# A four-layer graph network: rows of the norms on ScalarE, edge counts with a column of ones as weights, node factors inside layer 0

## The chip, the cores and the metric

One core of a Trainium2 chip runs the kernel. The metric is the device time of one execution in microseconds (us). The engines are named as in the profile: PE is TensorE, PEld its weight loads, DVE is VectorE, ACT is ScalarE, POOL is GpSimd, SP is SyncE (it only issues DMAs here). Each engine works through its own instructions in order and waits on semaphores for the others.

## The reference

There are 100,000 nodes with 64 features (f32) and 50,000 edges sorted by destination. Four layers follow each other, each of the form x = x + layer(relu(layernorm(x))):

```python
edge_index = jnp.stack([src, dst])
h = jnp.maximum(_layernorm(x, axis=-1), 0.0)
x = x + _L0_gnn_ref(h, L0_gnn_W, L0_gnn_b, edge_index)
...
x = x + _L1_gnn_ref(h, edge_index, edge_attr_32, L1_gnn_We, L1_gnn_be, ...)
x = x + _L2_gnn_ref(h, src, dst, L2_gnn_W, L2_gnn_b)
x = x + _L3_gnn_ref(h, L3_gnn_relation_weight, ..., src, dst, edge_type_16)
```

Layer 0 is a graph convolution: rows of h at the edges' sources are scaled by 1/sqrt(degree) at both ends, summed by destination, multiplied by a 64x64 matrix, then mapped by tanh of the row's length over the length. Layer 1 adds a product of edge attributes to the gathered row, applies relu, sums by destination, runs a two-layer perceptron, a leaky relu and a second layernorm with weights. Layer 2 is the mean over the incoming edges and one matrix. Layer 3 is an attention over 16 relations. The layernorm is (x - mean) / sqrt(var + 1e-5) along the 64 features; the relu behind it stands ahead of every layer.

## The kernel before, in words

**Tiling.** The nodes lie in 28 blocks. A block is 128 partitions by 28 nodes of 64 features, so 128x1792 elements; `NI` is the 28 nodes of a partition, `GROUPS` is 7 and `GW4` is 4, seven groups of four windows of 128 nodes. `rotate` (line 450) writes a stage as a list of parts `(part, lag, steps)`: in turn i every part works on block i - lag, in the order of the list. The first turns and the last ones are unrolled, between them is a hardware loop (`Fori`) whose body is four turns. Each engine has such a list for the same stage, and this order, written by hand, is the order of its queue. Every stage has two branches, `together` and `apart`; which of them runs is decided on the chip from the edges (`even`), and the trace is that of `together`, in which sums by destination are products with zero-one matrices.

**Stages.** norm0 makes the first layernorm and counts the edges of each node. Then come for layers 0 to 2 a stage node0, node1, node2: GpSimd gathers the rows of h at the edges' sources with indirect DMAs (`GR`, line 875, 14 a block), SyncE stores them in edge order and loads windows of 128 edges (`WIN`) back; VectorE makes zero-one matrices (`onehot`, line 2161, 128x512 each, seven a block), TensorE multiplies them with the windows (line 1198) on top of the node's own row (lines 1193, 1195), ScalarE copies the sums out (`t[0]` to `t[3]`, line 1529, tile `TT`), TensorE multiplies by the layer's matrix, VectorE adds the result to x, makes the next layernorm and SyncE stores the new h. The gathers of a layer can begin only when the whole h of the layer before is stored. Layer 3 (the logits, then node3) follows; the change leaves it alone.

**A layernorm of a block**, in all four stages: VectorE sums the rows (`TENSOR_REDUCE`), centres them into `C[s % 2]` in two halves (two buffers of C); ScalarE squares the halves into H (line 1418); VectorE sums the squares (line 1878); ScalarE takes the root (line 1422; in norm0 and node0 a root of its own, lines 1435 and 1484 to 1486); VectorE makes the reciprocal (line 1886) and then one instruction over all 128x1792 elements, `max(C, 0) * 1/std` into H (`relu_scaled`, line 1890). `block_done` lets SyncE store the block.

**norm0** on VectorE, in `norm_beside_products` (line 1955): seven one-hot matrices `o[0]` to `o[6]` of 128x512 (line 1929), a copy of the previous block's counts (`take_counts`), variance of the previous block, with `norm_variance` multiplying it by degree + 1, centring of this block, and last the reciprocal and rows of the previous block. TensorE makes each count as a product of its own: a zero-one matrix of 128x128 is the weights and one column of ones streams through it, 28 a block (line 1061). Between norm0 and the first gather VectorE makes the factors of all nodes (`dinv`, `rdeg`, `ident_eps`; lines 1969 to 1978), with a root by ScalarE in between.

**The lists.** On VectorE `together_parts` (line 2250) is the order of node0 to node2, on ScalarE the function that returns `[t[0], square, ...]` (lines 1590 to 1604), where `window_loads` (first, second, third) are window loads issued from ScalarE's queue. In node1 a second norm (`second_variance`, `second_give`, `root2`) follows the perceptron's, and `h[q]`, `r[q]` are ScalarE's steps of the perceptron. SyncE's list is in `layer_io` (line 730): in node0 and node1 a block is stored one turn later (`last = 2`) than in node2 (`last = 1`).

## Time and profile before

| | |
|---|---|
| time, median of 3 runs | 5053.82 us (5053.63 to 5061.02) |
| the profiled execution's own time | 5059.59 us |
| its span in the profile | 5057.9 us |
| busy: PE / PEld / DVE | 3565.8 us (70%) / 2273.2 us (45%) / 3988.4 us (79%) |
| busy: ACT / POOL | 1131.6 us (22%) / 1945.7 us (38%) |
| mean DMA rate | 140 GB/s |

The profile is one execution. Its span is 1.7 us under that execution's own time, which is 5.8 us over the median. Busy time counts neither the issuing of DMAs nor waits and branches. In the page's parts and in the groups by line, a row names the line of the code, the engine, the operation, the tile written and the tiles read (`out<-in`), shapes, count, then busy time, mean ns of one, and the idle time ahead with what ended it. A row of one line's extent gives the shortest, median and longest duration in ns, then the first and the last start in us. A timeline row gives the start in us, the duration in us, engine, line, operation and tiles; in brackets the wait ahead of it and what released it ("issue": nothing that the profile shows). An "x2" in a timeline row means two adjoining instructions under one start and one total. A windows row gives the window, its length, then busy us (and count) of PE, PEld, DVE, ACT and POOL, the granted TensorE clock as a share of full, the mean share of the DMA engines and GB/s.

### The profile page before, as it was taken

The page shows a single profiled execution, that of the slowest core. Times are in us where ns is not written, and L with a number is a line of the kernel's source. Part 1 is how long each engine was busy: PE and PEld are TensorE (multiplying, and loading weights), DVE is VectorE, ACT ScalarE, POOL GpSimd, SP SyncE. Part 2 cuts the span into 40 slices and gives each one's busy share as a digit, 9 for nine tenths or more (in the row PEclk, how much of TensorE's full clock was granted, in tenths as well). Part 3 has the DMA queues.
Part 4 walks back from the last instruction along what each step waited for, and adds up shares of the span by engine and source line. Part 5 has one row for each costly group of instructions (what it writes and reads, how often), then busy time and mean ns, then how long its engine had stood idle before and what let it go on. Part 6 is the DMA issues. An engine that isn't in the chain of part 4 may idle for free.

```text
span 5057.9 us, 73673 instructions
## 1 busy us (share of the span) xinstructions
PE 3565.8 (70%) x20763; PEld 2273.2 (45%) x20763; DVE 3988.4 (79%) x4144; ACT 1131.6 (22%) x1854; POOL 1945.7 (38%) x2019
## 2 busy tenths in 40 slices
PE   0577736666646888878715555399999999577777
PEld 0577724344324555555514444233333333266666
DVE  2777838888883888878848889699999999757777
ACT  0111103232322333333311122111111111033333
POOL 1000057444207443433037775166666666100000
PEclk9999996666668999889866666699999999789999
DMA  5445458878745555545427777422222222178886
GB/s 104 96 106 111 95 119 214 200 181 202 194 131 134 164 162 157 160 143 173 136 89 210 219 211 221 139 57 57 57 59 64 57 57 67 33 199 215 214 211 168
DMA packets 1242412, 706.18 MB, mean 140 GB/s; under 512 B 1151658, under 2 KB 1156113, under 8 KB 1241893
## 3 DMA queue, kind: packets, MB, share of 16 engines
q1 hardware_dynamic: 1033428, 597.89, 43.2%
q0 software_dynamic: 63568, 72.46, 7.0%
q10 hardware_dynamic: 145152, 33.09, 3.3%
q8 instruction: 72, 1.18, 0.1%
q14 instruction: 192, 1.56, 0.1%
HBM read 432.13 MB, written 279.94 MB: 141 GB/s over the span
## 4 chain that ended last, share of the span: by engine, by line
DVE 45%; PE 19%; issue 19%; DMA 4%; SPq 4%; POOL 3%; ACT 2%; DVEq 2%; ACTq 2%; POOLq 0%
DVE C L2363 10%; PE PS L1198 5%; DVE H L1890 3%; POOL GR L875 3%; DVE X L2195 3%; DVE A L2161 3%; DVE st L1878 3%; DVE C L2210 3%; DMA messages_d<-GR 3%; DVE PS L2204 3%; PE PS L1195 2%; DVE A L2184 2%; DVE A L2181 2%; DVE A L2223 2%; DVE A L1929 2%
## 5 line engine op out<-in xcount | busy, mean ns | idle before, releaser
L875 POOL DMA_INDIRECT GR<-h_odd,ix x1176 | 1141.9, 971 | 1087.7 <-issue 661.8
L875 POOL DMA_INDIRECT GR<-h_even,ix x784 | 775.9, 990 | 1179.2 <-DVEq L2151 712.5
L2363 DVE SCALAR_TENSOR_TENSOR C<-X,relcol,PS 128x896 f32<-128x896 f32 x896 | 962.2, 1140 | 61.0 <-PE PS L1381 29.0
L1381 PE MATMUL PS<-C,WR 128*64 128x512 f32 x3584 | 859.8, 605 | 18.7 <-DVE C L2363 17.0
L2161 DVE TENSOR_TENSOR A<-PS,local 128x512 f32<-128x512 f32 x784 | 530.7, 690 | 289.2 <-PE PS L1198 158.3
L1529 ACT ACTIVATE TT<-PS 128x512 f32<-128x512 f32 x448 | 243.9, 544 | 1314.3 <-PE PS L1198 1178.7
L1198 PE MATMUL PS<-A 128*64 128x128 f32 x3136 | 357.4, 341 | 226.2 <-DVE A L2161 118.2
L1198 PE MATMUL PS<-A,WIN 128*64 128x128 f32 x3136 | 361.6, 343 | 143.7 <-DVE A L2161 119.8
L1381 PEld LDWEIGHTS PS<-C,WR 128*64 128x64 f32 x3584 | 213.2, 135 | 539.2 <-DVE C L2363 393.7
L1061 PE MATMUL PS<-ones,A 128*128 128x1 f32 x1568 | 352.0, 353 | 136.0 <-DVE A L1929 132.5
L1061 PEld LDWEIGHTS PS<-ones,A 128*128 128x128 f32 x1568 | 342.7, 330 | 145.5 <-DVE A L1929 141.8
L1193 PE MATMUL PS<-ident,H 128*128 128x128 f32 x392 | 160.4, 409 | 334.7 <-DVE A L2161 198.7
L1198 PEld LDWEIGHTS PS<-A 128*64 128x64 f32 x3136 | 194.8, 162 | 328.6 <-DVE A L2161 102.5
L1878 DVE TENSOR_REDUCE st<-H 128x14 f32<-128x896 f32 x280 | 290.3, 1078 | 27.0 <-ACT H L1418 18.6
L1198 PEld LDWEIGHTS PS<-A,WIN 128*64 128x64 f32 x3136 | 196.2, 163 | 247.5 <-issue 115.6
L1418 ACT ACTIVATE H<-C 128x896 f32<-128x896 f32 x280 | 257.1, 945 | 223.9 <-DVEq L1870 126.8
L1195 PE MATMUL PS<-nF,H 128*128 128x128 f32 x784 | 197.6, 336 | 133.5 <-DVE A L2161 108.7
L1193 PEld LDWEIGHTS PS<-ident,H 128*128 128x128 f32 x392 | 67.5, 172 | 426.1 <-issue 241.5
L1195 PEld LDWEIGHTS PS<-nF,H 128*128 128x128 f32 x784 | 128.7, 202 | 248.2 <-DVE A L2161 133.5
L2195 DVE TENSOR_TENSOR X<-X,A 128x1792 f32<-128x1792 f32 x112 | 226.1, 2019 | 1.1
L1649 ACT ACTIVATE A<-GR 128x896 f32<-128x896 f32 x112 | 102.7, 943 | 463.3 <-DMA GR<-h_odd,ix 463.3
L1929 DVE TENSOR_TENSOR A<-iota,local 128x512 f32<-128x512 f32 x196 | 130.4, 690 | 90.5 <-PE PS L1061 58.4
(265 smaller groups left out, 5547.7 us busy)
## 6 DMA issues: line engine op xcount, KB each, us to landing
x_stream<-X SPq DMA_DIRECT2D x84, 896.0 KB, 3.8
X<-x_stream SPq DMA_DIRECT2D x84, 896.0 KB
h_even<-H SPq DMA_DIRECT2D x56, 896.0 KB, 5.3
messages_d<-GR SPq DMA_DIRECT2D x112, 448.0 KB, 5.5
h_odd<-H SPq DMA_DIRECT2D x56, 896.0 KB, 5.6
H<-h_odd SPq DMA_DIRECT2D x56, 896.0 KB
X<-in_x SPq DMA_DIRECT2D x54, 896.0 KB
A<-messages_d SPq DMA_DIRECT2D x1064, 32.0 KB
```

Source lines behind the costliest of these rows:

```text
L875: pool.indirect_dma_start(G[s][:, j * D:(j + 1) * D], None, SOURCE[phase], bass.IndirectOffsetOnAxis(ap=ix[s][:, j:j + 1], axis=0)).then_i ...
L1061: ins = nc.tensor.matmul(COUNTS[s][:, at:at + 1], ONEHOT[ONCE[g]][:, t * P:(t + 1) * P], ones[:, 0:1], start=True, stop=True)
L1195: nc.tensor.matmul(to, H[s][:, lo:lo + P], ident_eps[:, 0:P], start=True, stop=False)
L1198: ins = nc.tensor.matmul(to[w * D:(w + 1) * D, :], WIN[s % 2][:, (g * GW4 + t) * D:(g * GW4 + t + 1) * D], ONEHOT[ONCE[g]][:, t * P:(t + 1 ...
L1381: ins = nc.tensor.matmul(to[half * D:(half + 1) * D, :], weights, mask[:, lo:lo + SPLIT], start=r == 0, stop=r == RP - 1 + side)
L1418: nc.scalar.activation(half_of(H[s], half), half_of(C[s % 2], half), ACT.Square).then_inc(squared.sem, 1)
L1529: nc.scalar.activation(TT[:, lo:lo + width], AGG[q % 2][:, 0:width], ACT.Copy).then_inc(z_turned.sem, 1)
L1878: issue(v.tensor_reduce(spread_of(s, 0)[:, lo:hi], rows(H[s])[:, lo:hi, :], AX.X, ALU.add))
L1929: v.tensor_tensor(ONEHOT[ONCE[g]].rearrange("p (t e) -> p t e", e=P), iota[:, :].unsqueeze(1).broadcast_to([P, GW4, P]), spread(at, GW4, P ...
L2161: v.tensor_tensor(ONEHOT[ONCE[g]].rearrange("p (t e) -> p t e", e=P), SIDE[:, 0:P].unsqueeze(1).broadcast_to([P, GW4, P]), spread(at, GW4, P),
L2195: step(v.tensor_tensor(X[s][:, :], X[s][:, :], hidden_rows(s)[:, :], ALU.add))
L2363: v.scalar_tensor_tensor(out=to, in0=kinds, scalar=relcol[:, r:r + 1], in1=(TPS, TPD)[side][:, 0:CW], op0=ALU.is_equal, op1=ALU.mult).then ...
```

## The change

Four edits.

1. *Rows on ScalarE.* In norm0, node0, node1 (its second norm) and node2 VectorE stops at the reciprocal and signals `scale_ready`. ScalarE makes the rows: 28 activations of 128x64 per block, Relu with the node's 1/std as the scale from a column, in four parts `n4[0]` to `n4[3]` of seven, spread over ScalarE's list; the last one signals `block_done`. VectorE's centring now waits until the block two before it has been read out of the same C buffer (`rows_normed`).
2. *Counts.* Column g of `COUNT_ROWS` comes from a product whose weights are a window of `one_column` (zeros with one column of ones) and through which the zero-one matrix of 512 columns streams; seven products add up in one bank. ScalarE copies the bank out (`counts_keep`), TensorE turns it in four transposes (`counts_turn`), VectorE copies it into place. The order of VectorE's norm0 list changes.
3. *Node factors.* They are made in layer 0, inside `tile_indices` at turn 1, behind the indices of the first two blocks, and no longer ahead of the layer.
4. *The store of node2* goes one turn later, and the reciprocal's place in node0's list one place forward.

```diff
-        COUNTS = [MP[0], MP[1], OP[0], OP[1]]
+        COUNTS = [MP[0], MP[1]]
+        COUNT_ROWS = [OP[0], OP[1]]
+        count_rows = [TT[:, 512 * i:512 * (i + 1)] for i in range(2)]
...
-                last = 2 if n < 2 else 1
+                last = 2 if n < 3 else 1
...
+            step(nc.gpsimd.memset(one_column[:, :], 0.0))
+            step(nc.gpsimd.memset(one_column[:, GROUPS:GROUPS + 1], 1.0))
...
-            def counts(k, s, i):
...
-                for g in range(GROUPS):
                     pe.wait_ge(onehot_ready.sem, onehot_ready.value("norm0", k, GROUPS * s + g + 1))
-                    for t in range(GW4):
-                        at = g * GW4 + t
-                        ins = nc.tensor.matmul(COUNTS[s][:, at:at + 1], ONEHOT[ONCE[g]][:, t * P:(t + 1) * P], ones[:, 0:1], start=True, stop=True)
-                    ins.then_inc(onehot_used.sem, 1)
...
+                    nc.tensor.matmul(COUNT_ROWS[s % 2], one_column[:, GROUPS - g:GROUPS - g + P], ONEHOT[ONCE[g]],
+                                     start=g == 0, stop=g == GROUPS - 1).then_inc(onehot_used.sem, 1)
...
+            def counts_turn(k, s, i):
+                pe.wait_ge(counts_kept.sem, counts_kept.value("norm0", k, s + 1))
+                if i is None or i >= 2:
+                    pe.wait_ge(counts_taken.sem, counts_taken.value("norm0", k, s - 1))
+                for t in range(GW4):
+                    ins = nc.tensor.transpose(COUNTS[s % 2][:, t * P:(t + 1) * P], count_rows[s % 2][:, t * P:(t + 1) * P], ident[:, :])
+                ins.then_inc(counts_turned.sem, 1)
...
+                rotate(pe, [c[0], c[1], (counts_turn, 1, 0), *c[2:]])
...
+            def normed_rows(phase, quarter):
+                per = NI // 4
...
+                    act.wait_ge(scale_ready.sem, scale_ready.value(phase, k, s + 1))
+                    for node in range(quarter * per, (quarter + 1) * per):
+                        ins = nc.scalar.activation(H[s][:, node * D:(node + 1) * D], C[s % 2][:, node * D:(node + 1) * D], ACT.Relu,
+                                                   scale=spread_of(s, 0)[:, node:node + 1])
+                    if quarter == 3:
+                        ins.then_inc(block_done.sem, 1)
...
-            rotate(act, [(squares_of("norm0"), 0, 0), (norm0_root, 0, 0)])
+            def counts_keep(k, s, i):
+                act.wait_ge(onehot_used.sem, onehot_used.value("norm0", k, GROUPS * (s + 1)))
+                nc.scalar.activation(count_rows[s % 2], COUNT_ROWS[s % 2][:, :], ACT.Copy).then_inc(counts_kept.sem, 1)
+
+            def norm0_parts(counting):
+                n4 = [(normed_rows("norm0", q), 1, 0) for q in range(4)]
+                return [(squares_of("norm0"), 0, 0), (norm0_root, 1, 0), n4[0], n4[1], *counting, n4[2], n4[3]]
...
-                    return [t[0], square, (u_squares, AHEAD + 1, 0), root, t[1], (lengths, AHEAD + 1, 0), first, t[2], second,
-                            t[3], third]
+                    n4 = [(normed_rows("node0", q), AHEAD + 2, 0) for q in range(4)]
+                    return [t[0], square, (u_squares, AHEAD + 1, 0), root, t[1], (lengths, AHEAD + 1, 0), first, n4[0], n4[1], t[2], second,
+                            n4[2], t[3], third, n4[3]]
...
-                    return [(attribute_tiles, 0, 0), t[0], h[0], root2, t[1], r[0], square, h[1], root, t[2], r[1], h[2], t[3], r[2],
-                            h[3], r[3], square2, (message_tiles, 0, 0)]
+                    n4 = [(normed_rows("node1", q), AHEAD + 2, 0) for q in range(4)]
+                    return [(attribute_tiles, 0, 0), t[0], h[0], root2, t[1], r[0], square, n4[0], h[1], root, n4[1], t[2], r[1], h[2], n4[2],
+                            t[3], r[2], h[3], r[3], n4[3], square2, (message_tiles, 0, 0)]
...
-                    return [t[0], first, t[1], square, second, t[2], root, third, t[3]]
+                    n4 = [(normed_rows("node2", q), AHEAD + 2, 0) for q in range(4)]
+                    return [t[0], n4[0], first, t[1], n4[1], n4[2], square, second, t[2], n4[3], root, third, t[3]]
...
+            def scale_given(phase, k, s, nth):
+
+                dve.wait_ge(std_ready.sem, std_ready.value(phase, k, nth))
+                v.reciprocal(spread_of(s, 0), spread_of(s, 1)).then_inc(scale_ready.sem, 1)
+
+            def rows_normed(phase, k, s, i):
+
+                if i is None or i >= 2:
+                    dve.wait_ge(block_done.sem, block_done.value(phase, k, s - 1))
...
             def take_counts(k, s, i):
-                dve.wait_ge(onehot_used.sem, onehot_used.value("norm0", k, GROUPS * (s + 1)))
-                step(v.tensor_copy(nodes(rdeg, k * 4 + s), COUNTS[s][:, 0:NI]))
+                dve.wait_ge(counts_turned.sem, counts_turned.value("norm0", k, s + 1))
+                step(v.tensor_copy(nodes(rdeg, k * 4 + s).rearrange("p (g t) -> p g t", t=GW4),
+                                   COUNTS[s % 2][:, :].rearrange("p (t g) -> p g t", t=GW4)[:, 0:GROUPS, :]))
...
-                rotate(dve, [o[0], (take_counts, 1, 1), o[1], (norm_variance, 1, VARIANCE_STEPS + 2), o[2], o[3],
-                             (norm_center, 0, CENTER_STEPS), o[4], o[5], (norm0, 1, 2), o[6]], step)
+                rotate(dve, [o[0], o[1], o[2], (norm_center, 0, CENTER_STEPS), (take_counts, 1, 1), (norm_variance, 1, VARIANCE_STEPS + 2),
+                             o[3], o[4], (norm0, 1, 0), o[5], o[6]], step)
...
-            step(v.memset(col[:, 3:4], 0.0))
-            step(v.tensor_scalar(dinv[:, :], rdeg[:, :], 1.0, None, ALU.add))
-            dve.sem_inc(sqrt_in, 1)
-            dve.wait_ge(sqrt_out, 1)
...
+            def node_factors():
+                step(v.memset(col[:, 3:4], 0.0))
+                step(v.tensor_scalar(dinv[:, :], rdeg[:, :], 1.0, None, ALU.add))
+                dve.sem_inc(sqrt_in, 1)
+                dve.wait_ge(sqrt_out, 1)
...
                     dve.sem_inc(ix_ready.sem, 1)
+                    if n == 0 and i == 1:
+                        node_factors()
...
-                    return [o[0], x_sum, o[1], x_center, scaled(0), o[2], var, o[3], (lengths, late, 2), o[4], give, o[5],
+                    return [o[0], x_sum, o[1], x_center, scaled(0), o[2], var, o[3], (lengths, late, 2), give, o[4], o[5],
                             (shortened, late, 4), o[6]]
```

## Rows read from the trace of the kernel before

**Rows 1.** Page, chain of work that ended last, by engine
```profile
DVE 45%; PE 19%; issue 19%; DMA 4%; SPq 4%; POOL 3%; ACT 2%; DVEq 2%; ACTq 2%; POOLq 0%
```

**Rows 2.** Windows of norm0 to node2: busy PE, PEld, DVE, ACT, POOL; clock, DMA, GB/s
```profile
250.00:550.00 300.00, 217.35 (x968) 211.45 (x969) 234.36 (x295) 38.05 (x53) 0.00 (x0) 1.00 0.47 104
...
850.00:1250.00 400.00, 262.29 (x1379) 162.51 (x1379) 334.74 (x323) 123.76 (x170) 195.31 (x205) 0.65 0.78 194
...
1700.00:1860.00 160.00, 132.36 (x798) 89.29 (x796) 138.52 (x121) 58.12 (x104) 67.39 (x66) 0.96 0.57 164
...
2700.00:3100.00 400.00, 225.55 (x1556) 175.75 (x1556) 355.18 (x336) 78.33 (x130) 296.55 (x289) 0.68 0.74 217
```

**Rows 3.** Groups by line and shape, one line's extent, timeline in norm0
```profile
L1061 PE MATMUL PS<-ones,A 128*128 128x1 f32 x1568 | 352.0, 353 | 136.0 <-DVE A L1929 132.5
...
L1381 PE MATMUL PS<-C,WR 128*64 128x512 f32 x3584 | 859.8, 605 | 18.7 <-DVE C L2363 17.0
...
L1865 DVE TENSOR_REDUCE st<-X x28: 2009/2011/2020, 163.6 to 625.0; 128x28 f32<-128x1792 f32 x28
...
433.49 2.07 DVE L1878 TENSOR_REDUCE st<-H 128x14 f32<-128x896 f32 x2
...
436.44 1.29 DVE L1929 TENSOR_TENSOR A<-iota,local 128x512 f32<-128x512 f32 x2 [0.33 <-DVE st L1947]
...
439.70 2.33 DVE L1868 SCALAR_TENSOR_TENSOR C<-st,X 128x896 f32<-128x896 f32 x2
```

**Rows 4.** Timeline of node1, ScalarE with a bias column
```profile
1640.67 0.69 ACT L1537 ACTIVATE HT<-PS,b1c 128x512 f32<-128x512 f32 x1 [2.02 <-PE PS L1231]
...
1641.26 0.31 ACT L1422 ACTIVATE st<-st,lneps 128x28 f32<-128x28 f32 x1
```

**Rows 5.** Timeline at the ends of norm0 and of node0
```profile
639.55 2.02 DVE L1890 SCALAR_TENSOR_TENSOR H<-C,st 128x1792 f32<-128x1792 f32 x1
...
647.64 0.06 DVE L1969 MEMSET col<- 128x1 f32 x1 [6.07 <-issue]
...
660.25 0.29 DVE L1978 TENSOR_SCALAR nF<-ident,eps 128x128 f32<-128x128 f32 x1
...
663.25 0.97 POOL L875 DMA_INDIRECT GR<-h_even,ix  x1 [520.89 <-DVEq L2151]
...
1503.68 2.02 DVE L1890 SCALAR_TENSOR_TENSOR H<-C,PS 128x1792 f32<-128x1792 f32 x1
...
1514.28 0.94 POOL L875 DMA_INDIRECT GR<-h_odd,ix  x1 [183.12 <-issue]
```

**Rows 6.** One line's extent, and timeline of a block in node0
```profile
L2132 DVE TENSOR_REDUCE st<-H x28: 2007/2009/2020, 739.0 to 1486.6; 128x28 f32<-128x1792 f32 x28
...
1021.52 0.23 ACT L1486 ACTIVATE st<-st 128x28 f32<-128x28 f32 x1
...
1023.75 0.32 DVE L2140 RECIPROCAL st<-st 128x28 f32<-128x28 f32 x1
```

**Rows 7.** Timeline of a block in node1, TensorE and ScalarE
```profile
1782.61 1.78 ACT L1418 ACTIVATE H<-C 128x896 f32<-128x896 f32 x2
...
1783.15 0.49 PE L1195 MATMUL PS<-nF,H 128*128 128x128 f32 x2 [1.07 <-DVE A L2161]
...
1785.89 0.69 ACT L1537 ACTIVATE HT<-PS,b1c 128x512 f32<-128x512 f32 x1 [1.50 <-PE PS L1231]
```

**Rows 8.** Timeline of a block in node2, ScalarE and VectorE
```profile
2872.38 0.31 ACT L1422 ACTIVATE st<-st,lneps 128x28 f32<-128x28 f32 x1
...
2874.89 0.38 ACT L1529 ACTIVATE TT<-PS 128x256 f32<-128x256 f32 x1 [2.19 <-PE PS L1198]
...
2877.61 2.01 DVE L2181 TENSOR_TENSOR A<-PS,rdeg 128x1792 f32<-128x1792 f32 x1
...
2898.98 2.01 DVE L2181 TENSOR_TENSOR A<-PS,rdeg 128x1792 f32<-128x1792 f32 x1
```

**Rows 9.** Timeline of VectorE in node1, at a jump back
```profile
2018.58 0.17 DVE L2150 COPY ix<-src_q 128x14 int32 x1 [6.71 <-issue]
```

56 lines of the change are left out of this document (37 added, 19 removed).

## The prediction

> **What bounds the kernel now.** I read the chain that ended last first: VectorE is 45% of it, TensorE 19%, ScalarE 2% [rows 1]. That is a mean over unlike stages, so the windows by stage come next [rows 2]. VectorE is busy 78%, 84%, 87% and 89% in norm0, node0, node1 and node2; ScalarE 13%, 31%, 36% and 20%. The change takes one pass of 2.02 us per block from VectorE in each of the four and gives it to ScalarE as 28 small operations. So the question is in which stage VectorE alone sets the period, and where ScalarE's in-order queue closes a loop with it. The logits and node3 are untouched.
>
> **The price of ScalarE's rows.** 28 activations of 128x64 with a scale read from a column. Two neighbours whose bias is a column: the 512-wide one lasts 0.69 us, the next one starts 0.59 us after it and its 28 columns last 0.31 us [rows 4]. So queued neighbours overlap by 0.10. 36 more elements, at (0.69-0.31)/484 ns each, add 0.03: 0.34 alone, 0.24 queued, 6.7 us a block. Without overlap it would be 0.34 (9.5 us a block). A root over 28 columns without a column operand lasts 0.23 [rows 6], some 0.25 at 64 columns and 0.15 queued (4.2 us), the lower bound. I take 0.24, since both rows carry the same kind of operand.
>
> **norm0.** Before, 27 periods take 461.4 us, 17.1 each [rows 3]. The counts: 28 products of 353 ns, each with a load of a whole matrix ahead of it, become 7 of 512 columns (0.605 each by another 512-column product) [rows 3] and 4 turns of 128. TensorE was busy 72% of norm0 [rows 2], 12.4 us of 17.1; it falls to about 6 and leaves the chain. It idled 136 us there for VectorE's one-hots [rows 3], so it was at most half of the chain. ScalarE gains a copy of 512 columns: 0.6 without a bias column (0.69 with one [rows 4]), 0.5 queued.
> But the edit ties VectorE and ScalarE into a loop. There are two C buffers: in turn b VectorE gives the reciprocal of block b-1, and totals and centring of block b+1 wait until ScalarE has read block b-1 out of the same buffer. Meanwhile VectorE has five one-hots to make and then waits. VectorE's part: totals 2.01 and centring 2.33, 4.4 with gaps; the count copy 0.5 with its gap; variance and the two small operations 2.6, from 433.49 to 436.11, plus 0.3; two one-hots 1.3 plus 0.33; reciprocal 0.3, which starts a little early: 9.8 us. ScalarE's part: 28 x 0.24 + 0.1 + 0.5 = 7.3. Sum 17.1 to 17.3, the period of before. With 0.15 it would be 14.7, with 0.34 20.0. Only the first turn, which has no such wait, gains about 6 us. The last block pays: ScalarE's 6.8 us in place of 2.05, and the last counts have to be turned before its variance, so it is done at about 643.4 instead of 641.6 [rows 5].
> **Factors.** Before, they lie between norm0 and the first gather, 647.6 to 660.6, and the gather starts at 663.25 [rows 5]. After, VectorE makes them when the first two blocks' indices are out, under the first blocks' gathers (14 a block, 0.97 us each [rows 5]); if that cover were gone they would cost 13 us. What is late then is the landing of the last store. One boundary later it takes 1505.7 to 1514.3, 8.6 us from the last row to the first gather [rows 5]; so 643.4 + 8.6 = 652. Norm0 and factors together: **-11 us** (bounds -75 and +75 by the price above).
>
> **node0.** 27 periods take 747.6 us, 27.7 each [rows 6], VectorE in order throughout. The pass of 2.02 goes. The tanh result stands ready at 1021.75, and VectorE wanted it at 1023.75; 2.05 earlier it waits 0.1 to 0.3. ScalarE is busy 31% of 27.7, 8.6 us a block [rows 2], and issues window loads besides, which I put at as much again; with 6.7 more it is at about 24 of 26. It falls behind about 2 us at the block's end and has caught up by the squares of u, because t[3] is still 2 us ahead of the `scaled` that needs it. The new wait on C has a whole block of slack. The store is late by 10 us, in front of SyncE's loads and windows: it has been in order and stays in order. I take 27 x 1.7 = **-45** (bounds -55 and -10). DMA is at 0.78 mean share [rows 2] and would be at 0.84.
>
> **node1.** VectorE's pass lies on the chain: reciprocal, pass, one-hot, TensorE's sums, hidden(1), then ScalarE's root. Without it TensorE begins those sums 1.05 us earlier. ScalarE's h[1] starts at 1785.89 and would be ready at 1784.8, but the squares end at 1784.39 [rows 7] and n4[0] stands behind them: 7 x 0.24 = 1.7, to 1786.1. The gain is eaten: 27 x 0.15 = **+4** (bounds -28, +15).
>
> **node2.** VectorE's period is 21.4 us, 2877.61 to 2898.98, fully packed; it could be 19.4. ScalarE's order is the limit now. Before, it is: turn t[1], squares once the centring is there, second window loads, t[2], root at 2872.38, third loads, t[3] at 2874.89; then come the last products, and VectorE uses them at 2877.61. Of the 2.7 us between, t[3] takes 0.38 and the products, as I estimate, 0.8: 1.5 to spare [rows 8]. After: n4[1] and n4[2] (3.4) come between t[1] and the squares and push them by 1.2; n4[3] adds 1.7 before root and t[3]; t[1] itself is hardly earlier. 1.2 + 1.7 - 0.4 - 1.5 = +1.0: the period is 22.4. 27 x 1.0 = **+27** (bounds -54, if VectorE stays the limit, and +100 at 0.34). The store moved one block later costs nothing more: it must not wait inside the same body, and its landing is over before window loads are due.
>
> **Ends of layers.** In node0, node1 and node2 the last block's rows take 6.8 us after the reciprocal instead of 2.05, and the next layer's gathers wait for their store: 3 x 4.75 = **+14**.
>
> **Loop code.** At the jump back in node1's loop VectorE stands with no releaser for 6.71 us [rows 9]; this happens at all three jumps of its loop, and the period is 9 to 11 us longer there. SyncE stands at the same jumps. In node0 and node2 VectorE doesn't. Counted in the compiled program of before, the bodies are 299 instructions (VectorE, node1) and 494 (SyncE, node1), against 270 and 221 where it runs on. The change makes VectorE's node1 body about 285 and ScalarE's about 420 in node0, 400 in node2 and 310 in node1 (279, 257 and 166 now). I take it that VectorE's three stalls go (3 x 9.5 = **-28**, bounds -28 and 0) and that ScalarE's node0 and node2 loops now stall 6.7 at three jumps each, covered but for 5 us in node0 and 1 in node2 (**+18**, bounds 0 and +40).
> The Trainium skill, Runtime: NRT & Kernel Launch, Instruction fetch mechanics, says that an engine other than TensorE holds two pages of 256 instructions and that a taken branch to outside them stops it for a fetch. By that rule a body of 285 fits from most starting points and one of 420 from few; the stalls in these rows agree with it. It speaks against the change: every row given to ScalarE is also code in its loop.
>
> **Sum.** -11 -45 +4 +27 +14 -28 +18 = -21 us, against the profiled execution's 5059.6 us (span 5057.9). That execution is 0.1% above the median of 5053.8; taken off the median, the forecast is 5033 us.
>
> **Rivals.** *VectorE stays the limit* (0.20): ScalarE catches up in node2 as it does in node0, and its bodies don't stall. For it speaks that ScalarE is 20% busy there; against it, that its order is fixed and t[3] has 1.5 us. Then node2 gives -40 instead of +27 (67 less) and the +18 of its stalls drops out: 5033 - 67 - 18 = 4948.
> *Code fetch decides* (0.20, the slower side): ScalarE's longer bodies stop it at each jump back in node0, node1 and node2 with nothing to cover 6.7 us, and VectorE's node1 stalls stay. 9 x 6.7 = 60 in place of 18, and -28 drops out: 5033 + 42 + 28 = 5103, or 5083 if half of node2's are covered. It makes the kernel slower from about 5 uncovered jumps on (31 us). For it: two engines show the stall; against it: ScalarE mostly waits at a body's end.
> *No overlap of ScalarE's rows* (0.05): 0.34 each, norm0 and node2 +75 each, about 5180; rows 4 speak against it.
> *Gains and losses cancel* (0.17): node1's stalls stay and the rest is as forecast, 5061.
> That the other branch runs is no rival: the one-hot products are in the trace.
>
> **Chances.** The forecast has 0.38, and nearly all of it is faster. With the first rival faster is 0.56; no change (within 0.2%, 10 us, about what a measurement of this kernel can tell) is 0.18; slower 0.26. The range for 8 in 10 goes from 4945, which takes in the first rival's centre, to 5090, which leaves out the worst half of the code rival and the case without overlap; the likeliest case alone is 5010 to 5050.
>
> **What would show it.** norm0's centring waits for ScalarE, period 17.2; ScalarE's new row operations 0.33 each, 0.24 apart; first gather near 652; node0's period near 26; node1's unchanged with h[1] behind n4[0], and no 7 us stall of VectorE; node2's near 22.4 with VectorE waiting for TensorE's results product. A node2 at 19.5 or ScalarE idle without a releaser at jumps would prove me wrong on those terms.

## The result and the profile after

The changed kernel takes 4987.62 us (median of 4 runs, 4979.90 to 4990.57); the kernel before, in the runs beside it, 5054.15 us. The ratio is 0.9863, with a 95% interval of 0.9846 to 0.9880: 66.5 us less, where 21 less was forecast. The profiled execution is the shortest of the four (4979.90 us, span 4978.2) and the one of before was among the longer ones, so the two traces lie 79.7 us apart. From 3188.0 us on (3256.1 before) nothing is changed, and the two still differ by 11.6 us there; in the experiments below the same stretch lasts 1789 to 1804 us. So some ten of the 79.7 us are scatter.

The page of the changed kernel, its busy times and its chain by engine, which answers to [rows 1]:

```profile
PE 3417.4 (69%) x19699; PEld 2006.7 (40%) x19699; DVE 3763.1 (76%) x4032; ACT 1887.5 (38%) x5018; POOL 1941.4 (39%) x2021
...
DVE 36%; PE 24%; issue 16%; ACT 8%; DMA 5%; SPq 4%; POOL 3%; ACTq 3%; DVEq 1%; POOLq 0%
```

ScalarE is now on the chain, and TensorE has a larger share of it than before, though it works less. Where the time went is read from the extents of one line per stage (shortest, median, longest ns; first and last start). Before, for node1 and node2 (norm0 and node0 stand in [rows 3] and [rows 6]):

```profile
L2218 DVE TENSOR_TENSOR A<-C,PS x28: 2020/2020/2022, 1616.4 to 2567.9; 128x1792 f32<-128x1792 f32 x28
...
L2181 DVE TENSOR_TENSOR A<-PS,rdeg x28: 2012/2015/2025, 2662.4 to 3232.2; 128x1792 f32<-128x1792 f32 x28
```

After, norm0, node0, node1, node2:

```profile
L1906 DVE TENSOR_REDUCE st<-X x28: 2014/2020/2021, 164.0 to 662.9; 128x28 f32<-128x1792 f32 x28
...
L2189 DVE TENSOR_REDUCE st<-H x28: 2007/2010/2020, 771.3 to 1466.9; 128x28 f32<-128x1792 f32 x28
...
L2279 DVE TENSOR_TENSOR A<-C,PS x28: 2020/2021/2022, 1600.9 to 2490.4; 128x1792 f32<-128x1792 f32 x28
...
L2240 DVE TENSOR_TENSOR A<-PS,rdeg x28: 2012/2024/2026, 2589.0 to 3159.2; 128x1792 f32<-128x1792 f32 x28
```

| | forecast | 27 periods before | after | difference |
|---|---|---|---|---|
| norm0 | 0, less some 6 at its start | 461.4 | 498.9 | +37.5 |
| start of the first gather (norm0 and factors) | -11 | 663.3 | 694.9 | +31.6 |
| node0 | -45 | 747.6 | 695.6 | -52.0 |
| node1 | +4, and -28 for the stalls | 951.5 | 889.5 | -62.0 |
| node2 | +27, and some +3 for stalls | 569.8 | 570.2 | +0.4 |

Norm0 is the large surprise on one side, node1 and node2 on the other. The timeline of one block of norm0 after:

```profile
399.77 2.24 ACT L1454 ACTIVATE H<-C,st 128x64 f32<-128x64 f32 x9
...
402.13 2.02 DVE L1906 TENSOR_REDUCE st<-X 128x28 f32<-128x1792 f32 x1 [2.01 <-ACT H L1454]
404.18 2.33 DVE L1909 SCALAR_TENSOR_TENSOR C<-st,X 128x896 f32<-128x896 f32 x2
...
410.88 5.37 PE L1066 MATMUL PS<-A,one_column 128*128 128x512 f32 x8 [8.64 <-DVE A L1980]
...
411.70 3.45 ACT L1454 ACTIVATE H<-C,st 128x64 f32<-128x64 f32 x14 [1.58 <-DVE st L1937]
...
416.29 0.60 ACT L1466 ACTIVATE TT<-PS 128x512 f32<-128x512 f32 x1 [1.14 <-PE PS L1066]
416.42 1.90 DVE L1980 TENSOR_TENSOR A<-iota,local 128x512 f32<-128x512 f32 x3 [2.62 <-PE PS L1066]
416.78 3.44 ACT L1454 ACTIVATE H<-C,st 128x64 f32<-128x64 f32 x14
```

Fourteen rows take 3.44 us, 0.246 each: the price of ScalarE's rows was forecast at 0.24 and holds. VectorE's totals wait 2.01 us for ScalarE's rows, as forecast; but it also waits 2.62 us for TensorE, which had been given up as a cause, and ScalarE stands in the middle of its rows, 1.14 us, for the same count products. The waits of that stretch, 250 to 550 us, some 16 blocks (engine, line, waited for; total us, times, longest us):

```profile
DVE A L1980 <- PE PS L1066: 65.2, 32, 3.8
...
DVE st L1906 <- ACT H L1454: 31.9, 16, 2.0
ACT TT L1466 <- PE PS L1066: 27.2, 16, 2.3
```

VectorE waits 4.1 us a block for TensorE, 2.0 for ScalarE, and ScalarE 1.7 for TensorE. The window of the same stretch, which answers to the first of [rows 2]:

```profile
250.00:550.00 300.00, 147.15 (x289) 59.79 (x288) 183.78 (x257) 151.83 (x513) 0.00 (x0) 0.77 0.45 98
```

The granted clock is 0.77, before it was 1.00. Two of the page's groups:

```profile
L1454 ACT ACTIVATE H<-C,st 128x64 f32<-128x64 f32 x3136 | 780.8, 335 | 130.8 <-issue 79.3
...
L1066 PE MATMUL PS<-A,one_column 128*128 128x512 f32 x392 | 253.1, 789 | 269.8 <-DVE A L1980 269.8
```

There are 392 records of count products, 14 a block and not 7: each f32 product of the program is two records. One takes 0.789 us in the mean, not the 0.605 of [rows 3]; neighbours overlap, so they keep TensorE busy for 253.1 over 28, 9.0 us a block.

### The profile page after: what moved, and what is told of

Read it like the earlier page. It is cut to its first block, busy times and chain, and to the rows that moved or that the text cites. A ratio compares the mean times of both kernels' runs of the same rounds, so it can differ in the third digit from the quotient of the medians.

```text
span 4978.2 us, 74375 instructions
## 1 busy us (share of the span) xinstructions
PE 3417.4 (69%) x19699; PEld 2006.7 (40%) x19699; DVE 3763.1 (76%) x4032; ACT 1887.5 (38%) x5018; POOL 1941.4 (39%) x2021
## 4 chain that ended last, share of the span: by engine, by line
DVE 36%; PE 24%; issue 16%; ACT 8%; DMA 5%; SPq 4%; POOL 3%; ACTq 3%; DVEq 1%; POOLq 0%
DVE C L2426 10%; PE PS L1216 5%; ACT H L1454 4%; DMA messages_d<-GR 4%; PE PS L1066 3%; DVE X L2254 3%; POOL GR L883 3%; DVE A L2220 3%; ACTq L1624 2%; PE PS L1399 2%; DVE PS L2263 2%; DVE C L2271 2%; DVE A L2240 2%; DVE A L2243 2%; DVE A L2284 2%
## 5 line engine op out<-in xcount | busy, mean ns | idle before, releaser
L1454 ACT ACTIVATE H<-C,st 128x64 f32<-128x64 f32 x3136 | 780.8, 335 | 130.8 <-issue 79.3
L1568 ACT ACTIVATE TT<-PS 128x512 f32<-128x512 f32 x448 | 242.8, 542 | 726.8 <-PE PS L1216 617.4
L1216 PE MATMUL PS<-A 128*64 128x128 f32 x3136 | 344.6, 331 | 226.0 <-DVE A L2220 115.0
L1066 PE MATMUL PS<-A,one_column 128*128 128x512 f32 x392 | 253.1, 789 | 269.8 <-DVE A L1980 269.8
L1213 PE MATMUL PS<-nF,H 128*128 128x128 f32 x784 | 187.5, 322 | 107.3 <-DVE A L2220 94.4
L1066 PEld LDWEIGHTS PS<-A,one_column 128*128 128x128 f32 x392 | 92.8, 256 | 410.1 <-DVE A L1980 340.4
L1701 ACT ACTIVATE TT<-PS 128x512 f32<-128x512 f32 x56 | 33.5, 598 | 533.6 <-PE PS L1399 533.6
```

Source lines behind the costliest of these rows:

```text
L1066: nc.tensor.matmul(COUNT_ROWS[s % 2], one_column[:, GROUPS - g:GROUPS - g + P], ONEHOT[ONCE[g]], start=g == 0, stop=g == GROUPS - 1).then_ ...
L1216: ins = nc.tensor.matmul(to[w * D:(w + 1) * D, :], WIN[s % 2][:, (g * GW4 + t) * D:(g * GW4 + t + 1) * D], ONEHOT[ONCE[g]][:, t * P:(t + 1 ...
L1454: ins = nc.scalar.activation(H[s][:, node * D:(node + 1) * D], C[s % 2][:, node * D:(node + 1) * D], ACT.Relu, scale=spread_of(s, 0)[:, no ...
L1568: nc.scalar.activation(TT[:, lo:lo + width], AGG[q % 2][:, 0:width], ACT.Copy).then_inc(z_turned.sem, 1)
```

## Experiments

All are the changed kernel with one part altered, unless the text says otherwise. Where the rows go back to VectorE, its wait `rows_normed` goes too. A time without a ratio is that of a single run. Spans of stages are read as above, one profile each.

**Norm0 with the rows on VectorE.**

```diff
             def norm0(k, s, i):
-                scale_given("norm0", k, s, s + 1)
+                rstd("norm0", k, s, s + 1)
+                relu_scaled(s)
+                dve.sem_inc(block_done.sem, 1)
...
-                return [(squares_of("norm0"), 0, 0), (norm0_root, 1, 0), n4[0], n4[1], *counting, n4[2], n4[3]]
+                return [(squares_of("norm0"), 0, 0), (norm0_root, 1, 0), *counting]
```

> The changed kernel with one part undone: in norm0 the rows are again one pass of VectorE; counts, factors and node0 to node2 stay changed. Theory (the loop between VectorE and ScalarE, with ScalarE's copy of the counts inside it, is what made norm0 longer than before, 18.5 us a block against 17.1, and TensorE's 28 small count products were what held norm0 before): norm0 falls to VectorE's own work, about 15.5 us a block, 80 us less than changed, time near 4908 us, VectorE idle under 1 us a block. Rival (the chain from the last one-hot over the slower count products of 0.79 us to the copy and the turns sets the period, whoever makes the rows): the period stays at 17 or more, time 4950 or above.

Measured 4945.92 us, ratio to before 0.9773 (0.9757 to 0.9789). Norm0 (165.3 to 621.8, 16.9 a block) is 42 us shorter than in the changed kernel, not 80, and near the rival's number. Its timeline shows what is left:

```profile
412.60 1.29 DVE L1979 TENSOR_TENSOR A<-iota,local 128x512 f32<-128x512 f32 x2 [0.33 <-DVE H L1930]
...
415.93 1.90 DVE L1979 TENSOR_TENSOR A<-iota,local 128x512 f32<-128x512 f32 x3 [2.04 <-PE PS L1066]
```

VectorE has 15.0 us of work and waits 2.04 for TensorE. There are three buffers for the one-hot matrices, and the first of a block takes the buffer of the last of the block before, so it waits until TensorE has worked through all seven of that block.

**The copy of the counts behind the rows.**

```diff
-                return [(squares_of("norm0"), 0, 0), (norm0_root, 1, 0), n4[0], n4[1], *counting, n4[2], n4[3]]
+                return [(squares_of("norm0"), 0, 0), (norm0_root, 1, 0), *n4, *counting]
```

> The changed kernel, but ScalarE copies the counts out behind all four parts of norm0's rows, not between the second and the third. Theory (ScalarE stands 1.1 us in the middle of its rows for the count products of the same block, and VectorE's centring pays it): norm0 18.5 - 1.2 - 0.5 = 16.8 to 17.3 us a block, 32 to 45 us less in all, near 4945 beside the changed kernel's 4987. Rival (the count chain itself sets the period): no shorter, since the copy then comes later still for the next turn of the counts.

Measured 4950.34 us (the kernel before 5062.78 beside it), norm0 165.8 to 621.3, 16.9 a block. So the place of one copy was worth 43 us. The wait for ScalarE is gone, and VectorE now waits 3.59 and 0.89 us a block for TensorE. Two kernels with the rows on different engines, and both stop at 17.0 in the loop: the same product chain.

**The counts of before, rows on ScalarE.** `counts` and `take_counts` are those of before, without `counts_keep` and `counts_turn`.

```diff
-                rotate(pe, [c[0], c[1], (counts_turn, 1, 0), *c[2:]])
+                rotate(pe, [(counts, 0, 0)])
```

> The changed kernel with the counts of before: 28 products with a zero-one matrix as weights, no copy by ScalarE, no turns; the rows of norm0 stay on ScalarE. Theory (in the changed norm0 the loop of VectorE's reciprocal, 28 rows of 0.24 and centring is the limit, and the counts only lengthen it by ScalarE's 1.1 us wait and 0.5 us copy): about 17.2 us a block, so 35 us less than changed in norm0, and TensorE's clock stays at full. Rival (28 products hold it): 18 us or more a block.

Measured 4972.14 us, norm0 165.3 to 637.5, 17.5 a block (17.7 in the loop), the clock 1.00. The number is near the theory's, but for another reason: VectorE waits 87.2 us for TensorE in 300 us and not once for ScalarE. Its waits in that stretch (engine, line, waited for; total us, times, longest):

```profile
DVE A L1968 <- PE PS L1068: 87.2, 34, 4.4
```

**TensorE's idle time filled.** The kernel of the first experiment, with products that nobody reads.

```diff
-                rotate(pe, [c[0], c[1], (counts_turn, 1, 0), *c[2:]])
+                def filler(k, s, i):
+                    for _ in range(24):
+                        nc.tensor.matmul(OP[2][:, 0:P], ident[:, :], ident[:, :], start=True, stop=True)
+                rotate(pe, [c[0], c[1], (counts_turn, 1, 0), c[2], (filler, 0, 0), *c[3:]])
```

> The kernel with norm0's rows on VectorE alone, and 24 products of 128 columns on TensorE behind the third count product of each block, whose results nobody reads. Theory (TensorE's count products take 0.85 us each in place of 0.50 because it stood idle for 7 us before them and gets half its clock, and this holds norm0 at 17.0 us a block): with the idle time filled the granted clock of 250 to 550 us rises from 0.80 to 0.95 or more, the products take 0.50, and norm0 falls to 15.5 us or less a block, 40 us less. Rival (the order of the queue holds norm0, whatever the clock): 16.5 to 17 or, since TensorE is busier, more.

Measured 4941.99 us, norm0 162.9 to 614.8, 16.7 a block. Its window, and two rows of its timeline:

```profile
250.00:550.00 300.00, 228.63 (x1147) 145.98 (x1147) 236.79 (x299) 46.93 (x69) 0.00 (x0) 0.97 0.49 109
```

```profile
408.77 1.98 PE L1066 MATMUL PS<-A,one_column 128*128 128x512 f32 x4 [1.94 <-DVE A L1982]
...
410.91 1.90 DVE L1982 TENSOR_TENSOR A<-iota,local 128x512 f32<-128x512 f32 x3 [1.60 <-PE PS L1066]
```

The clock is granted (0.97, in the kernel without filler 0.80) and four records take 1.98 us, 0.50 each. Yet in 13 of the 18 blocks from 250 to 550 us VectorE still waits 1.60 of the 2.04 us. In the other five it waits 2.9 to 3.2 us, and in the one that ends at 394.3 us the granted clock is low in spite of the filler (0.53 from 392.0 to 394.5 us). In the blocks of 1.60 us the clock gives back 0.4 us of the wait, the smaller part; what holds norm0 is where the one-hots stand.

**The one-hots spread, rows on VectorE.** The kernel of the first experiment, reordered:

```diff
-                rotate(dve, [o[0], o[1], o[2], (norm_center, 0, CENTER_STEPS), (take_counts, 1, 1), (norm_variance, 1, VARIANCE_STEPS + 2),
-                             o[3], o[4], (norm0, 1, 2), o[5], o[6]], step)
+                rotate(dve, [(norm_center, 0, CENTER_STEPS), o[0], (take_counts, 1, 1), o[1], (norm_variance, 1, VARIANCE_STEPS + 2),
+                             o[2], o[3], (norm0, 1, 2), o[4], o[5], o[6]], step)
...
-                rotate(pe, [c[0], c[1], (counts_turn, 1, 0), *c[2:]])
+                rotate(pe, [(counts_turn, 1, 0), *c])
...
-                return [(squares_of("norm0"), 0, 0), (norm0_root, 1, 0), *counting]
+                return [*counting, (squares_of("norm0"), 0, 0), (norm0_root, 1, 0)]
```

`counts_keep` gets a lag of 1.

> The changed kernel with norm0's rows on VectorE and its one-hot matrices spread: centring first, then one-hot, counts, one-hot, variance, two one-hots, rows, three one-hots; TensorE turns the last block's counts ahead of this block's products, and ScalarE copies them out ahead of the squares. Theory (with the rows on VectorE, norm0 stood at 17.0 us a block because VectorE waited 2.04 for the products of the last one-hot, which TensorE makes at half its clock after standing idle, and there are three buffers for the matrices): the wait goes and the period is VectorE's own 15.0 to 15.3, 45 to 54 us less than the 4946 of the kernel with norm0's rows on VectorE alone, so 4895 to 4900. Rival (17.0 comes from the loads and stores of the rows, since two kernels with unlike orders both gave it): it stays at 17.0.

Measured 4895.16 us, ratio to before 0.9659 (0.9643 to 0.9675):

```profile
L1905 DVE TENSOR_REDUCE st<-X x28: 2009/2011/2022, 163.2 to 565.7; 128x28 f32<-128x1792 f32 x28
```

14.9 us a block, and VectorE waits for TensorE 2.6 us in all in 300. Between the last one-hot of a block and the first of the next stand totals and centring, 4.4 us, in which TensorE catches up, at a clock of 0.82. The rival, loads and stores as the limit, falls.

**The same order, rows on ScalarE.** DVE, PE and ACT lists as above, but with `(norm0, 1, 0)` giving the reciprocal alone and ScalarE's list `[*counting, squares, root, *n4]`.

> The changed kernel with norm0's one-hots spread and the counts copied and turned first, as in the kernel of 14.9 us a block, but with the rows on ScalarE as the change has them. TensorE is then out of the way, and what is left is the loop that the prediction named: centring waits until ScalarE has read the block before last out of the same buffer, and ScalarE can begin only at VectorE's reciprocal. Theory: centring 4.7, one-hot and copy and one-hot 1.9 with gaps, variance 2.9, two one-hots 1.6, reciprocal 0.3, ScalarE's 28 rows 6.9 and its copy of the counts beside: 18.2 to 18.6 us a block, norm0 as long as in the changed kernel, and VectorE waits 5 us a block for ScalarE's rows. Rival (there is no such loop; TensorE's products were all that held the changed norm0): 14.9 or less, since VectorE has 2.05 us less to do.

Measured 4964.81 us, norm0 163.1 to 636.8, 17.5 a block (17.9 in the loop). Its waits from 250 to 550 us, and its timeline:

```profile
DVE st L1906 <- ACT H L1454: 70.4, 17, 4.9
```

```profile
406.28 2.02 DVE L1906 TENSOR_REDUCE st<-X 128x28 f32<-128x1792 f32 x1 [3.10 <-ACT H L1454]
```

So the loop over two C buffers exists: it costs 4.1 us a block (70.4 over 17), what VectorE waits for TensorE meanwhile lies inside the same time, and the rows on ScalarE make norm0 2.6 us a block longer than the one pass on VectorE. In this order two more one-hots of VectorE lie in the loop than in the changed kernel's.

**Factors ahead of the layer.** 
```diff
                 step(v.memset(ST[:, :], 0.0))
+                if n == 0:
+                    node_factors()
...
-                    if n == 0 and i == 1:
-                        node_factors()
```

> The changed kernel with one part undone: the node factors are made ahead of layer 0's first indices, as before. Theory (they lay on the path between norm0 and the first gather; under the gathers they cost nothing): in the changed kernel 5.2 us lie between ScalarE's last row of norm0 (689.7) and the first gather (694.9), here VectorE's 13 us of factors begin near 687, so the first gather starts near 705, 10 us later, and so does all behind it. Rival (the landing of the last store holds the gather anyway): under 3 us.

```profile
699.11 0.29 DVE L2030 TENSOR_SCALAR nF<-ident,eps 128x128 f32<-128x128 f32 x1
...
701.87 0.97 POOL L883 DMA_INDIRECT GR<-h_even,ix  x1 [560.27 <-DVEq L2208]
```

In the changed kernel that gather starts at 694.91, 7.0 us earlier. But norm0 also ends earlier in this profile; ScalarE's last rows, after and here:

```profile
682.94 6.79 ACT L1454 ACTIVATE H<-C,st 128x64 f32<-128x64 f32 x28 [0.40 <-DVE st L1937]
```

```profile
680.58 6.79 ACT L1454 ACTIVATE H<-C,st 128x64 f32<-128x64 f32 x28 [0.39 <-DVE st L1937]
```

From the end of these rows to the gather 5.2 us pass after and 14.5 here: moving the factors is worth 9.3 us, near the 10 of the theory. The whole took 5007.56 us, 19.9 more than the changed kernel; most of that is node1, 907.2 us against 889.5 in 27 periods, which this edit doesn't touch (more on that below).

**Node1 with its rows on VectorE.** 
```diff
             def second_give(k, s, i):
-                if beside["stats"]:
-                    scale_given("node1", k, s, 2 * s + 2)
-                    return
                 rstd("node1", k, s, 2 * s + 2)
                 relu_scaled(s)
```

ScalarE's node1 list is without the four parts.

> The changed kernel with one part undone: in node1 the rows are again one pass of VectorE. Before to changed, node1's 27 periods went from 951 to 889 us; with the code of VectorE moved and nothing else they went to 930. Theory (about 22 us came from the code's place, the other 40 from the rows, which let TensorE and ScalarE begin 1.5 us earlier in most blocks): 925 to 935 here, 40 us above changed. Rival (the rows gain nothing and the code's place all of it, as predicted): 890 to 900.

Measured 5017.40 us, node1 1597.8 to 2523.8, 925.9 us in 27 periods, 36.4 more than in the changed kernel; the prediction had the rows cost 4. The size is less sure than it looks: in the ten kernels here whose node1 is that of the changed one (itself among them), the same 27 periods last 885.8 to 913.9 us, 896 in the middle. So the rows are worth 12 to 40 us, and 30 is the better number.

**VectorE's code moved, nothing else.** The kernel before with:

```diff
+            for _ in range(128):
+                dve.wait_ge(even_in, 1)
             dve_layer(1)
```

> The kernel before with 128 waits that are already met (64 instructions in the compiled program) on VectorE ahead of layer 1, nothing else. Theory (VectorE's 6.3 us stands at node1's three jumps back come from where its loop of 299 instructions lies in the code, and they cost 9 to 11 us each): they vanish or at least change, and node1's 27 periods fall by 28 to 31 us from 951, time near 5025. Rival (they come from something that the 28 fewer rows on VectorE changed, or from SyncE, which stands 6.1 us at the same jumps and isn't touched here): the three periods of 44 to 46 us stay.

Measured 5038.92 us beside 5062.78. The row that answers to [rows 9]:

```profile
2013.03 0.17 DVE L2150 COPY ix<-src_q 128x14 int32 x1 [0.64 <-DVE X L2195]
```

6.71 us have become 0.64, at all three jumps, with not one instruction of the loop altered. Node1 goes from 951.5 to 929.6, 21.9 us, not 28: SyncE still stands 6.1 us at these jumps and every fourth period is 1.3 us longer. (Stands of SyncE, and times from a jump to the next instruction, are read from the records of the jump's branch.) That a taken branch to a place outside the two pages of code that an engine holds costs a fetch is what the Trainium skill says (Runtime: NRT & Kernel Launch, Instruction fetch mechanics). These traces agree in that VectorE's jump takes 6.3 or 0.3 us by the place of its code alone; that it is a fetch, no trace shows.

**Node1's list.** In one kernel h[1] and its root stand ahead of the first quarter of rows, in another the last quarter stands a turn later, behind the attribute copies.

```diff
-                    return [(attribute_tiles, 0, 0), t[0], h[0], root2, t[1], r[0], square, n4[0], h[1], root, n4[1], t[2], r[1], h[2], n4[2],
+                    return [(attribute_tiles, 0, 0), t[0], h[0], root2, t[1], r[0], square, h[1], root, n4[0], n4[1], t[2], r[1], h[2], n4[2],
                             t[3], r[2], h[3], r[3], n4[3], square2, (message_tiles, 0, 0)]
```

```diff
-                    return [(attribute_tiles, 0, 0), t[0], h[0], root2, ...
-                            t[3], r[2], h[3], r[3], n4[3], square2, (message_tiles, 0, 0)]
+                    return [(attribute_tiles, 0, 0), (n4[3][0], AHEAD + 3, 0), t[0], h[0], root2, ...
+                            t[2], r[1], h[2], n4[2], t[3], r[2], h[3], r[3], square2, (message_tiles, 0, 0)]
```

> The changed kernel with one place altered in ScalarE's list of node1: the first quarter of the rows stands behind h[1] and its root, not ahead of them. The prediction said that this quarter (1.7 us) eats what the missing pass of VectorE gives; in the changed kernel node1's periods are 34.5 us in some blocks and 32.9 in most. Theory (in the blocks of 34.5 us h[1] does wait for it): these blocks go to 32.9 or below, and node1's 27 periods from 889 to 875 or less. Rival (TensorE's own queue splits the blocks into 34.5 and 32.9): 885 to 897 as now.

> The changed kernel with one place altered in ScalarE's list of node1: the last quarter of the rows stands one turn later, behind the attribute copies and ahead of t[0], where ScalarE waits over 2 us for TensorE, and no longer ahead of the second squares and the message copies. Theory (node1's blocks are 34.5 us long where this quarter, 1.7 us, stands ahead of the message copies that TensorE waits for, and 32.9 where it doesn't hold them): the blocks of 34.5 go, node1's 27 periods fall from 889 to 880 or less. Rival (VectorE's and TensorE's own chain makes the two lengths): 885 to 897 as in the kernels so far.

Measured 4981.03 and 4984.80 us; node1 890.3 and 889.5, against 889.5. The two lengths stay, as 32.7 and 34.3 us in the first kernel and in the second as 32.9 and 34.5, block for block as in the changed one. Neither quarter makes the split, and what does stays open.

**Node2 with its rows on VectorE.** 
```diff
-                    elif beside["stats"]:
+                    elif beside["stats"] and phase != "node2":
                         scale_given(phase, k, s, s + 1)
...
-                    return [t[0], n4[0], first, t[1], n4[1], n4[2], square, second, t[2], n4[3], root, third, t[3]]
+                    return [t[0], first, t[1], square, second, t[2], root, third, t[3]]
```

The later store stays.

> The changed kernel with one part undone: in node2 the rows are again one pass of VectorE (the later store stays). Theory (VectorE sets node2's 21.4 us with the pass, and without it ScalarE's order gives 20.8, which the jumps give back): node2's periods go to 21.4 with no stand of ScalarE at the jumps, its 27 periods stay at 570 to 578, and the whole is within 5 us of the changed kernel. Rival (the rows on ScalarE are a clear gain in node2, or a clear loss): node2 differs by over 15 us.

Measured 4988.19 us; node2 2583.0 to 3158.8, 575.8 us against 570.2. A wash, as the theory had it, made of two parts: inside the loop ordinary periods are 21.5 us with the pass and 20.9 in the mean without; the three at the jumps are 21.9 with it and 24.2 to 24.8 without. The 5.6 us between the two sums come from the start: the second to the fourth period last 23.3, 24.2 and 23.2 us here and 20.1, 23.0 and 20.7 in the changed kernel. The kernel before, which also has the pass on VectorE, has 21.5, 21.4 and 22.0 there and 569.8 us in all. Of the change's edits in node2 only the later store is left in this kernel, and no run takes the store alone. Around the first of the jumps, after and here (columns as in any timeline):

```profile
2752.11 0.60 ACT L1568 ACTIVATE TT<-PS 128x512 f32<-128x512 f32 x1 [0.84 <-PE PS L1229]
...
2755.31 0.38 ACT L1568 ACTIVATE TT<-PS 128x256 f32<-128x256 f32 x1 [0.73 <-issue]
2762.03 0.60 ACT L1568 ACTIVATE TT<-PS 128x512 f32<-128x512 f32 x1 [6.34 <-issue]
```

```profile
2755.74 0.60 ACT L1568 ACTIVATE TT<-PS 128x512 f32<-128x512 f32 x1 [1.70 <-PE PS L1216]
...
2758.75 0.38 ACT L1568 ACTIVATE TT<-PS 128x256 f32<-128x256 f32 x1 [2.21 <-PE PS L1216]
2762.86 0.60 ACT L1568 ACTIVATE TT<-PS 128x512 f32<-128x512 f32 x1 [3.73 <-PE PS L1216]
```

In both kernels SyncE stands over 6 us at these jumps, so it isn't what costs. ScalarE's 6.3 us are what is left; no run takes them away and leaves the rows, so this is argued and not shown.

**ScalarE's code moved, and ScalarE's loop lengthened.** The first is the changed kernel with waits ahead of layer 2, the second the kernel before with waits inside node2's turns.

```diff
+            for _ in range(256):
+                act.wait_ge(even_in, 1)
             act_layer(2)
```

```diff
-                    return [t[0], first, t[1], square, second, t[2], root, third, t[3]]
+                    def longer(k, s, i):
+                        for _ in range(58):
+                            act.wait_ge(even_in, 1)
+                    return [(longer, 0, 0), t[0], first, t[1], square, second, t[2], root, third, t[3]]
```

> The changed kernel with 256 waits that are already met (128 instructions in the compiled program) on ScalarE ahead of layer 2, nothing else. In the changed kernel ScalarE and SyncE both stand 6.0 to 6.5 us at node2's three jumps back, and those periods are 24.2 to 24.8 us against 20.5 to 21.3. Theory (where ScalarE's 373 instructions lie in the code decides its stand, and it is what lengthens these periods): ScalarE's stand there goes or shrinks and node2 falls by 8 to 11 us, from 570 to about 560. Rival (SyncE's stand, which stays, is what costs): the three periods stay at 24 or more.

> The kernel before with 58 waits that are already met (29 instructions in the compiled program) put into each turn of ScalarE's list in node2, so that its loop has 374 instructions in place of 257, as many as in the changed kernel (373), and does the same work. Theory (the length of ScalarE's loop is what makes it stand 6 us at node2's jumps back, and this lengthens three periods by some 3 us): the stand appears here too, 5.8 to 6.6 us, and node2's periods at the jumps go from 21.9 to 24 or more; the others stay near 21.4. Rival (the rows themselves, or the later store, bring the stand): no stand, 21.4 to 22 throughout.

Measured 4991.43 us, and 5059.70 beside 5062.84. Both theories fell in part. Moved by 128 instructions, ScalarE still stands 6.49 us:

```profile
2765.34 0.60 ACT L1568 ACTIVATE TT<-PS 128x512 f32<-128x512 f32 x1 [6.49 <-issue]
```

and node2 is 570.4. With 374 instructions of which 116 are mere waits, the time from the jump to the first instruction is 2.7 to 2.9 us where it was 0.2, and node2's periods don't change (570.3), since ScalarE waits there for TensorE anyway. So neither place nor length alone gives the 6.3 us; length brings a stand, and its size was not settled.

**The best kernel of the study** is the spread one with the moved quarter of node1 in it.

> The kernel of 4895 us (norm0's rows on VectorE, one-hots spread) with the last quarter of node1's rows moved as in the kernel beside it. Theory: 4895 less what the move gives there, so 4880 to 4895. Rival: no gain, 4895.

Measured 4890.32 us, ratio to before 0.9670 (0.9654 to 0.9686), not to be told from the 0.9659 of the spread kernel. Either is 2% faster than the changed kernel.

## Why the prediction was wrong

The sign and the clear gain were right, and 4987.6 lies in the range; the size, 21 us against 66.5, isn't. Three steps carry that.

*Norm0, "it falls to about 6 and leaves the chain"* (46 us too good at the last row, 689.7 us for 643.4). TensorE's part was mis-sized: its count products keep it busy 9.0 us a block, 253 in all, where 7 x 28 x 0.605 = 119 were reckoned. The 0.605 is that of one record, and a product is two; [rows 3] has it, with x1568 for 28 x 28 = 784 products. And I summed it as work, while it acts through three buffers: all seven one-hots stand between one variance and the next centring, VectorE waits 4.1 us a block for their products, and ScalarE 1.7 with its rows half made. The loop that I priced at 17.1 to 17.3 is real: the changed kernel's periods alternate between 18.1 and 19.3 us, ScalarE waits 1.1 and 2.3 us in the middle of its rows in them, and both less that wait give 17.0 to 17.1. That wait is the term that the sum lacked. With the one-hots spread the loop has two more of them and not the copy, hence 17.9. The price of a row, the number that I took to decide norm0, was right. The gain of the first turn was not: its period is 13.8 us, 2.3 and not 6 under that of before.

*Factors.* "so 643.4 + 8.6" asked 8.6 us from the last row to the gather; it is 5.2 (689.7 to 694.9), against 21.7 before. By experiment 9.3 of these 16.5 us are the factors' move. The other 7.2 fit what VectorE stood idle between its last row and the factors before, 6.07 us [rows 5]: now ScalarE's last rows run meanwhile.

*Node0, -45:* measured -52.0, 1.93 us a block, nearly the whole pass. ScalarE kept up, as argued; the term was 7 us short. No run takes node0's rows back, so this is read from the two traces.

*Node1, "the gain is eaten", +4:* the step that failed most clearly. In one sort of block nothing is gained: VectorE's reciprocal to its next sums takes 3.9 us, as before, h[1] comes no earlier, and the block lasts 34.5. But even there n4[0] isn't the reason, since with it behind h[1] these blocks last 34.3. And most blocks last 32.9. I followed one link of one block of before and took the rest of the block as fixed. The rows are worth some 30 us in node1, and why some blocks don't gain is open.

*Node1's stalls, -28:* VectorE's went, as forecast, and SyncE's stayed. By themselves VectorE's are worth 21.9 us (27 beside the 956.7 that node1 lasts in the kernel before with node2's ScalarE loop lengthened).

*Node2, +27:* ordinary periods fell by 0.6 us where +1.0 was forecast. I had n4[3] add its whole 1.7 us ahead of root and t[3]. The timeline of after, at that place:

```profile
2752.60 0.81 ACT L1454 ACTIVATE H<-C,st 128x64 f32<-128x64 f32 x3
2753.28 0.34 ACTq L1624 DMA_DIRECT2D WIN<-messages_d  x1
2753.32 0.58 ACT L1454 ACTIVATE H<-C,st 128x64 f32<-128x64 f32 x2
2753.77 0.34 ACTq L1624 DMA_DIRECT2D WIN<-messages_d  x1
2753.80 0.57 ACT L1454 ACTIVATE H<-C,st 128x64 f32<-128x64 f32 x2
2754.27 0.34 ACTq L1624 DMA_DIRECT2D WIN<-messages_d  x1
2754.27 0.30 ACT L1440 ACTIVATE st<-st,lneps 128x28 f32<-128x28 f32 x1
```

ScalarE's queue issues the next window loads while the rows that it has handed on are still being worked off. From t[2] to t[3], 2752.11 to 2755.31, 3.20 us pass with the seven rows of n4[3] between them, and 3.01 (2755.74 to 2758.75) in the kernel whose node2 has no rows on ScalarE. So 1.7 us of rows next to a group of loads cost 0.2, and the first rival's claim for node2, that ScalarE catches up, came nearer than the forecast.

*ScalarE's stalls, +18:* in node2 they came, 6.3 us for the 6.7 predicted, and the periods there are some 3.5 us longer than their neighbours, where 1 us each was set down. In node0 they didn't come, and the 15 us set down for them were not lost.

*Ends of layers, +14:* this one held. From the last start of each extent above to the next layer's first gather it is 3.7, 4.5 and 4.9 us longer than before (gathers at 1498.3, 2521.2 and 3188.0, before at 1514.3, 2594.2 and 3256.1), 13 us in all.

From gather to gather the three layers came out 90 us better than forecast and norm0 43 worse (31.6 + 11), with 12 us of scatter behind them, so the total looks closer than its terms. Of the rivals, the first had the sign of the error, but with 4948 it overshot, since it took norm0 over from the forecast and gave node2 40 us.

## What to carry to other kernels

Before an engine is struck off the chain because its work halves, look at the buffers between it and its feeder: work that is cheap in sum still stops the feeder when it comes in one bunch behind few buffers, and spreading the pieces (here 2.0 us a block, 54 us) needs no engine at all. A copy that waits for another engine goes behind, not into, a run of operations that a third one waits for: its place alone was 43 us here. And for each stage ask anew who should do a pass: the same pass moved to ScalarE went with a gain in node0 (read from the traces alone), gained in node1, gained next to nothing in node2, and lost in norm0.

## What the runs showed of the hardware

A 512-column f32 product is two records of TensorE. In the kernel with norm0's rows on VectorE the second to the fourth record after 6.5 us of idling start 0.85 us apart at a granted clock of 0.50 (1.2 GHz). Seven us further on they start 0.43 us apart at 1.00 (2.4 GHz). The windows of the two stretches:

```profile
409.40:412.00 2.60, 2.58 (x3) 1.18 (x4) 2.57 (x3) 0.00 (x0) 0.00 (x0) 0.50 0.00 0
...
416.00:418.00 2.00, 1.33 (x3) 0.67 (x4) 2.00 (x4) 0.40 (x1) 0.00 (x0) 1.00 1.09 236
```

With the idle time filled the mean clock from 250 to 550 us was 0.97, without 0.80.

The stand at a loop's jump back comes in several sizes: 6.2 to 6.3 us (VectorE and SyncE in node1, ScalarE in node2), 4.2 and 2.7 to 2.9 (ScalarE), and 0.2 to 0.3. ScalarE's loop of node1, 282 instructions in all these kernels, jumps in 0.2 us in the changed kernel and stands in the kernel with norm0's rows on VectorE, whose code ahead of it is shorter:

```profile
1812.40 0.38 ACT L1548 ACTIVATE ET<-PS 128x256 f32<-128x256 f32 x1 [4.45 <-issue]
```

Node1 is 9 us longer there (898.7 against 889.5). With the counts of before, where ScalarE stands 4.2 us as well, it is 913.9 us, the periods at the jumps being 36.8, 38.2 and 40.7. With the factors ahead of the layer it is 907.2 without any such stand, since more blocks are 34.5 us long. So an edit to one stage went with up to 24 us in a later, untouched one; the place of the code accounts for part of that, and the rest is open. A difference between two kernels is best read stage by stage, and one of under 25 us in node1 is not to be trusted from one pair.
